# The order of the gate and value products in the gated part of two local-attention layers

### What does this kernel compute?

```python
def _layer(x, wqkv, qs, ksc, wo, lg, lb, w1, b1, w2, b2):
    ...
    x = x + o @ wo
    h = shift_token(x)
    mu = h.mean(-1, keepdims=True)
    var = h.var(-1, keepdims=True)
    h = (h - mu) / jnp.sqrt(var + 1e-05) * lg + lb
    h = h @ w1 + b1                    # 128 -> 2 * 341
    a, g = jnp.split(h, 2, axis=-1)    # a: value, g: gate
    h = a * jax.nn.gelu(g, approximate=False)
    x = x + h @ w2 + b2
    return x
```

### What was edited?

Before, the six products go gate, value, gate, value, gate, value, with one gelu after each gate product. Now all three gate products come first with the three gelus, and then the three value products. Bank LO + 1 still takes products 0, 2 and 4 and bank LO products 1, 3 and 5; the waits follow: products 2, 3 and 4 wait for gelus 1, 2 and 3, product 5 waits for the first `hidT`. The six steps in the order of the streams, of weight 1 each, get weights 0.6, 0.6, 0.6, 1.2, 1.2, 1.2; their sum falls from 6 to 5.4.

```diff
--- before.py
+++ after.py
@@ tensor engine, local_layer
                 for u in range(6):
-                    j, half = u // 2, 1 - u % 2
+                    j, half = u % 3, 1 - u // 3
                     if u == 0:
                         pe.wait_ge(*at(s, "hT", b, 1))
-                    if u in (2, 4):
-                        pe.wait_ge(*at(s, "gel", b, u // 2))
-                    if u in (3, 5):
-                        pe.wait_ge(*at(s, "hid", b, u // 2))
+                    if 2 <= u < 5:
+                        pe.wait_ge(*at(s, "gel", b, u - 1))
+                    if u == 5:
+                        pe.wait_ge(*at(s, "hid", b, 1))
                     c0 = half * HID + j * P
                     nc.tensor.matmul(ps[0:HB[j], LO + 1 - u % 2, :], lw_1[:, l, c0:c0 + HB[j]], hT[1][:, :],
                                      start=True, stop=True).then_inc(sem(s, "g_ps"), 1)
@@ scalar engine, local_layer
                 for u in range(6):
-                    j = u // 2
-                    if u % 2 == 0:
+                    j = u
+                    if u < 3:
                         act.wait_ge(*at(s, "g_ps", b, u + 1))
                         n = HB[j]
                         nc.scalar.activation(gel[0:n, j, :], ps[0:n, LO + 1 - u % 2, :], ACT.Gelu,
@@ vector engine, local_layer
                 for u in range(6):
-                    if u % 2:
-                        j = u // 2
+                    if u >= 3:
+                        j = u - 3
                         n = HB[j]
                         dve.wait_ge(*at(s, "g_ps", b, u + 1))
                         dve.wait_ge(*at(s, "gel", b, j + 1))
@@
 _LOCAL = ([2] + [1.1] * 6 * NT + [3] + [1] * 8 + [2.2, 1] * LP + [2] + [2.6, 1.5, 1.2, 1.2] * LP
-          + [1] * 4 + [3, 2.62, 4.75, 4] + [1] * 6 + [1.5, 3])
+          + [1] * 4 + [3, 2.62, 4.75, 4] + [0.6, 0.6, 0.6, 1.2, 1.2, 1.2] + [1.5, 3])
```

### Where does the old version spend its time?

How to read it: one execution, slowest core, us unless ns; L and a number is a source line. 1 busy time by engine, 2 the same in 40 slices (tenths; PEclk the granted TensorE clock), 3 DMA queues, 4 the chain that set the end, 5 groups by cost and what they waited for, 6 DMA issues and landing times.

```text
span 3600.2 us, 55049 instructions
## 1 busy us (share of the span) xinstructions
PE 2790.3 (78%) x21184; PEld 1503.7 (42%) x21184; DVE 1785.4 (50%) x3636; ACT 1656.3 (46%) x2283; POOL 541.6 (15%) x338
## 2 busy tenths in 40 slices
PE   4767677877878878777878778787888788687777
PEld 2343343444335444445335444445335443343333
DVE  3344446454564554564554554654554653545332
ACT  1324235444744457443754457443664447335521
POOL 0123303030030300330030300321020300300000
PEclk9689889888989889888889989887988988776958
DMA  3000000000000000000000000000000000000000
GB/s 105 4 11 11 14 1 11 1 14 1 1 14 4 12 2 4 12 14 2 1 14 1 14 2 4 11 4 12 1 4 12 12 1 1 14 1 1 4 1 3
DMA packets 24093, 32.03 MB, mean 9 GB/s; under 512 B 6242, under 2 KB 20492, under 8 KB 22796
## 3 DMA queue, kind: packets, MB, share of 16 engines
q1 hardware_dynamic: 23820, 28.30, 3.1%
HBM read 11.28 MB, written 2.10 MB: 4 GB/s over the span
## 4 chain that ended last, share of the span: by engine, by line
issue 58%; PE 20%; POOL 9%; DVE 8%; ACT 5%; SPq 0%; DMA 0%; POOLq 0%; DVEq 0%; ACTq 0%
POOL l_c L1068 3%; PE ps L551 3%; POOL rn L1072 3%; PE ps L565 3%; DVE stack L1237 2%; ACT prob L914 2%; POOL l_c L1075 2%; POOL rstd L1043 1%; PE ps L543 1%; PE ps L516 1%; PE ps L780 1%; PE ps L501 1%; PE ps L731 1%; PE ps L710 1%; ACT L914 1%
## 5 line engine op out<-in xcount | busy, mean ns | idle before, releaser
L1237 DVE TENSOR_REDUCE stack<-ps 128x2 fp32r<-128x1024 f32 (+3 forms) x768 | 734.9, 957 | 872.9 <-PE ps L524 860.3
L914 ACT ACTIVATE prob<-ps 128x1024 f32<-128x1024 f32 (+3 forms) x768 | 622.5, 811 | 748.6 <-PE ps L551 743.8
L1043 POOL TENSOR_TENSOR rstd<-mv,m_half 128x4 f32<-128x4 f32 x64 | 64.6, 1009 | 2776.3 <-DVE mv L1147 2776.3
L551 PE MATMUL ps<-QM,KT 32*128 32x512 f32 (+3 forms) x1536 | 382.2, 493 | 73.2 <-DVE stack L1237 38.8
L524 PE MATMUL ps<-KT,QT 24*128 24x512 f32 (+3 forms) x1536 | 386.7, 500 | 0.0
L659 PE MATMUL ps<-lw_qkv,xsT 128*128 128x512 f32 x384 | 238.4, 715 | 52.5 <-DVE ssum L1318 39.0
L551 PEld LDWEIGHTS ps<-QM,KT 32*128 32x128 f32 x1536 | 161.4, 205 | 252.4 <-issue 163.6
L516 PE MATMUL ps<-mask_h,ident_h 128*128 128x128 bf16 x1024 | 159.8, 243 | 80.5 <-DVE stack L1237 71.0
L543 PE MATMUL ps<-mask_h,ident_h 128*128 128x128 bf16 x1024 | 158.9, 243 | 65.8 <-ACT prob L914 50.6
L1068 POOL TENSOR_TENSOR l_c<-l_c,l_s 128x512 f32<-128x512 f32 x128 | 167.6, 1320 | 242.4 <-DVE ssum L1318 242.3
L1072 POOL TENSOR_TENSOR rn<-ssum,m_half 128x16 f32<-128x16 f32 x64 | 187.6, 2930 | 30.5 <-DVE ssum L1323 30.1
(11 more groups left out here) (178 smaller groups left out, 4667.7 us busy)
## 6 DMA issues: line engine op xcount, KB each, us to landing
l_v<-l_v SPq DMA_DIRECT2D x16, 520.0 KB, 4.5
l_v<-l_v SPq DMA_DIRECT2D x16, 390.0 KB, 5.9
xin<-in_L_attn_x_dram SPq DMA_DIRECT2D x8, 256.0 KB, 2.8
e_wv<-in_L_ffn_expert_wv_dram SPq DMA_DIRECT2D x1, 2048.0 KB
out_dram<-yo SPq DMA_DIRECT2D x8, 256.0 KB, 2.3
lw_qkv<-in_L_ffn_wqkv_dram SPq DMA_DIRECT2D x1, 1536.0 KB
e_pr<-n_L_ffn_expert_proj_dram SPq DMA_DIRECT2D x4, 256.0 KB
lw<-in_L_ffn_w_dram SPq DMA_DIRECT2D x1, 682.0 KB
```

Of the source, the lines that this page charges most:

```text
L551: nc.tensor.matmul(ps[:, SK + x, 0:L - q0], KT[r:r + SLOT, g, j * P:(j + 1) * P], QM[r:r + SLOT, g % 2, q0:L], start=(s == "C"), stop=True ...
L914: nc.scalar.activation(prob[:, slot(n):slot(n) + 2, q0:L], ps[:, SK:SK + 2, 0:L - q0], ACT.Exp, scale=float(HD) ** -0.5).then_inc(sem(s, " ...
L1237: nc.vector.tensor_reduce(stack[:, 0, i, h:h + 2, MSLOT], ps[:, SC:SC + 2, 0:N], X, ALU.max, negate=True).then_inc(sem(s, "mx"), 1)
```

### How fast was the old version?

| what | value |
|---|---|
| time, median of 3 | 3604.39 us |
| time of the profiled execution | 3602.16 us |
| span of the profiled execution | 3600.2 us |
| TensorE (PE) matmul busy | 2790.3 us (78%) |
| VectorE (DVE) busy | 1785.4 us (50%) |
| ScalarE (ACT) busy | 1656.3 us (46%) |
| GpSimd (POOL) busy | 541.6 us (15%) |
| ACT's exp of the loops, L914 | 622.5 us, 768 instructions |
| ACT's silu of the experts, L1013 | 76.4 us, 128 instructions |
| mean granted TensorE clock | 0.857 of full speed |

### What was predicted before the run?

The prediction took TensorE's in-order stream, stopping for banks or the loop's exp, to bound the kernel where the change acts. Gains of 7 us from table loads and 8 us from waits gave 3604 - 15 = 3589 us; expected 3590, range 3573 to 3609 us.

### Faster or slower?

The change made the kernel slower, where 0.4% faster was forecast.

A forecast was written before the change was run, and what follows sets the result against it.

The forecast's parts named there:

- table switches would go: On ScalarE, gated parts: 7 to 9 gelu/exp switches go as the gelus lie closer, 8 x 2 x 1.283 = 21 us of ScalarE.
- a third of this time reaches the end: Of ScalarE's 21 us from fewer table loads, perhaps a third, 7 us, reaches the end through exps that come earlier.
- the part that was taken as the example: Gated part at 1558 us, where an exp between gelu 2 and gelu 3 cost two loads of 1.28 us.
- TensorE's waits before the six products shrink by 8 us: In the gated parts: a third of TensorE's 25.5 us of waits for gelu and hidden product gained, 8 us.
- product 2 would find its bank free: In the six products: product 2's bank is already free while product 1's 0.69 us gelu follows at once.
- The way to the other side: Held-back exps and weights shifting the local layer: 1 us lost in each of 16 parts, 3620 us; slower, chance 0.15.
- the sum of 7 + 8 us: Whole kernel: earlier exps 7 us plus shorter TensorE waits 8 us, 15 us less, 0.4% faster.
- three gelus in a row holding an exp back: In each gated part: three gelus with their load, 3.35 us, hold one exp of the loop back.

### Why was the prediction wrong?

The main cause of the measured slowdown is the sum of the placement weights, not the new order of the products. The diff also changed the six weights of the gated part from 1 each to 0.6 three times and 1.2 three times, and that lowered their sum by 0.6 of 109.07. With the new order and weights of sum 6 the kernel took 3608.27 us, and with all weights 1, 3605.79 us, beside 3607.92 us of the kernel before, run at the same time. With the old order and the new weights it took 3647.48 us, 1.0113 [1.0069, 1.0157] of before.

- **That table switches would go** was right. It was forecast that 7 to 9 switches between gelu and exp would go, and nine went: the loads before a gelu fell from 27 to 18, those before an exp from 128 to 119, and ScalarE was busy for 21.2 us less. The gates need not have moved closer for it: with the new order and all weights 1 the same nine went. The Trainium skill, page "ScalarE: Activation LUTs", section "What ACT_TABLE_LOAD costs", puts a load at about 1283 ns and adds a drain of about 1380 ns to each switch. The trace has the 1283 ns; it shows no drain: the exp behind the gelus at 1592.45 us has its load at 1593.15 us, 0.70 us after that gelu's start, and starts itself at 1594.45 us, 1.30 us later.
- **That a third of this time reaches the end**, 7 us, failed. Nothing that could be measured came through: with the new order alone, and the same nine switches gone, the ratio was 0.9989 [0.9969, 1.001], and 1.0004 [0.9982, 1.0026] with the sum kept. ScalarE had slack. In the part that was taken as the example, three exps of the loop spanned 13.6 us before and 14.0 us after, with two loads fewer. Half of the gated parts in the main loop, those of the first local layer, moreover stand behind the last pair of the turn, where no exp could come between the gelus; from the first gate product to the first product of the next stage such a part took 8.83 us before (1693.80 to 1702.63 us) and 8.72 us after (1733.12 to 1741.84 us).
- **That TensorE's waits before the six products shrink by 8 us** failed too. It was expected that product 2 would find its bank free, but it takes the bank of product 0 and still has to wait for the first gelu. The waits were 25.5 us and became 33.3 us: three of the six products now wait for a gelu where two did, and these waits rose from 24 (15.4 us) to 32 (28.4 us), while those for a hidden product fell from 10.1 to 4.9 us. Together with the wait behind the six products, which fell from 47.8 to 36.5 us, the gated parts gained 3.5 us, and 6.4 us with the new order alone.
- **The way to the other side was named and then given too little weight.** The prediction said that the weights, whose sum is 0.6 smaller, shift the rest of the local layer to worse places in the loop, put at 1 us in each of 16 parts with 3620 us as the result, and left 0.15 for slower. The mechanism is the one that happened; by the medians the size was 53.6 us in the first four runs and 30 us in the second four, by the ratios 1.4 and 1.0%. The step that failed is this term: it was left out of the sum of 7 + 8 us altogether and priced at 16 us beside it, where the new weights alone, with the old order, cost 40 us. It was counted by gated parts, but a local layer has 75 steps, and all that stand ahead of the gated part move. The other half of that sentence, three gelus in a row holding an exp back, cost nothing that shows: with the new order alone the ratio was 0.9989 [0.9969, 1.001].

How the displaced places cost time can be followed in the traces. At the place where a turn of the main loop loses most, VectorE's maximum for a local layer stood ahead of the loop's 0.68 us max reduction and now stands behind it; TensorE then waits 1.95 us instead of 1.27 before it may use the local layer's banks, the granted clock falls to the 1.2 GHz level right behind the wait, and the same 32 products take 1.98 us instead of 1.10. In the changed kernel three exps that spanned 9.35 us span 12.5 us in four of five turns. The longer wait and the fall of the clock go with VectorE's order and with nothing else that was changed: they are there, and the three exps span 10.97 to 12.49 us, in all 20 turns of four traces in which VectorE has the new weights, whichever the other engines have, and in none of 20 turns of four traces in which it has the old ones. At a second place VectorE's reciprocal and multiply for a local layer now stand behind a 1.23 us max reduction of the loop, and TensorE waits 1.31 us. Summed over the 64 places with such a reciprocal, the reciprocals start 76 to 78 us behind the products that they wait for, against 66 us before.

Putting VectorE's stream back, while the streams of the other engines stay displaced, brought the time back to that of before: 0.9997 [0.9977, 1.0016]. (Displaced means: put in order by the new weights.) So the displaced order on VectorE is necessary for the loss. It is not the whole of it: displaced alone, it cost 1.0028 [1.001, 1.0046], a fifth to a quarter of the effect. The rest comes only when the other engines are displaced along with VectorE, and which of the changed pairs carries it was not tried apart.

Part of the loss shows as slower products and not as waits. Between the profiles of before and after PE's busy time rose by 51.6 us for the same 21184 products, with the mean granted clock down from 0.857 to 0.839. That a half-rate state follows idle time of the engine is what the Trainium skill's page "TensorE: Matmul & The Clock Gate", section "What's actually happening", says. The 40 turns above agree: the clock fell behind the longer wait every time and behind the shorter one never. But a wait does not always bring it down: with VectorE's stream alone displaced, the 1.31 us wait at the second place left it at the 2.4 GHz level in five of five turns. How the whole loss divides between waits and clock stays open, and it varies from run to run: the second trace of the changed kernel was 27.6 us longer than before with 2.2 us more busy time and a mean granted clock of 0.856, and the trace with the new weights alone was 46.4 us longer with 8.7 us more (in both some hundred product records are missing, which makes the busy time look a little shorter).

### What carries over to other kernels?

When the streams of several engines are merged by relative weights, a local edit of the weights is global: keep the sum of the edited piece, or compare the order of every engine's stream before and after, and look for pairs that swapped far from the edit. Test a reordering and its weights apart; here the idea of the change was harmless and its side effect cost 1%. Table loads that disappear from an engine which mostly waits for another are no gain until the wait that ends last gets shorter, so look at the start times of what the loop waits for.

### What did the runs show of the hardware?

- Runs of one kernel scatter more than the first three showed: the kernel before ranged from 3593.29 to 3626.01 us over two sets of 19 runs, 0.9%, and the changed kernel from 3629.7 to 3666.34 us over two sets of four. The two ranges still do not meet.
- TensorE's clock fell to the 1.2 GHz level behind a wait of 1.95 or 1.96 us in 20 of 20 turns, and at the same place stayed at the 2.4 GHz level behind a wait of 1.26 or 1.27 us in 20 of 20. The fall cost more than the wait: of the 3.1 us that a turn of the first trace of the changed kernel lost there, 0.68 us is the longer wait, and 1.8 us is what two groups of products (1.10 and 1.09 us before, 1.98 and 1.97 us after) took longer.
- Early in the program the recorded clock did not tell the speed of the products. In the stretch from 72 to 142 us the granted clock was 0.62 in one trace of the changed kernel and 1.00 in the other, and PE's busy time was about the same:

```profile
72.00:142.00 70.00, 51.31 (x320) 21.92 (x320) 18.92 (x25) 23.88 (x35) 0.00 (x0) 0.62 0.00 1
```

and in the second trace:

```profile
72.00:142.00 70.00, 53.32 (x314) 21.77 (x312) 18.69 (x24) 22.79 (x33) 0.00 (x0) 1.00 0.00 1
```

In this second trace the weight loads of L524 took 280 to 284 ns from 82 to 112 us, beside a median of 181 ns in the kernel before from 600 us on, so the engine was at the slower rate although 1.00 is recorded. Such a gap moves the mean clock of a trace: 0.38 x 70 us are 0.007 of this span (an estimate), and differences of that size between mean clocks say nothing.

- More idle time on TensorE need not lengthen a stretch: in one trace with VectorE's stream alone displaced, that of the fastest of ten runs, 12.3 us more idle time in five turns came with 20.1 us less busy time for the same products.
